# One core, adaLN block with linear attention and routed experts: the place of two transposes in TensorE's step

**Profiler page.** The page is one execution under the profiler, slowest core; times in us unless marked ns, Lnnn a source line. Parts: engine busy times, 40 slices in busy tenths (PEclk is TensorE's granted clock), DMA queues, the critical chain, the costliest instruction groups (busy, mean ns, idle before and its releaser), DMA issues.

```text
span 743.5 us, 34059 instructions
## 1 busy us (share of the span) xinstructions
PE 681.5 (92%) x10144; PEld 595.4 (80%) x10144; DVE 601.3 (81%) x2346; ACT 508.2 (68%) x1380; POOL 403.4 (54%) x745
## 2 busy tenths in 40 slices
PE   3997989999999999999999999999996299999992
PEld 1376878888888888888888888888885199999992
DVE  7755668888988888888988888898886578888882
ACT  1274667877877787787777778777763177777771
POOL 2223445555546555555555555565553257777795
PEclk9998899999999999999999999999998599999996
DMA  2245643443444344344344334433430645555440
GB/s 75 67 105 159 175 105 99 111 115 97 108 112 102 100 115 109 97 110 117 96 109 115 97 102 118 103 100 109 112 98 25 193 118 146 136 139 140 133 130 14
DMA packets 118838, 81.99 MB, mean 110 GB/s; under 512 B 15887, under 2 KB 113441, under 8 KB 118800
## 3 DMA queue, kind: packets, MB, share of 16 engines
q1 hardware_dynamic: 111840, 63.20, 34.4%
q0 software_dynamic: 6528, 17.72, 6.5%
q10 hardware_dynamic: 432, 0.61, 0.3%
HBM read 49.87 MB, written 32.15 MB: 110 GB/s over the span
## 4 chain that ended last, share of the span: by engine, by line
PE 73%; DVE 9%; issue 7%; DMA 4%; SPq 3%; ACT 1%; POOL 1%; DVEq 0%; POOLq 0%; ACTq 0%
PE ring L1143 9%; PE ring L992 8%; PE ring L984 8%; PE o_ps L1009 7%; PE f_ps L949 5%; PE f_ps L1109 4%; PE o_ps L1153 4%; PE f_ps L1153 4%; PE ring L1081 4%; PE o_ps L1002 3%; DVE scoresT L648 3%; PE m_ps L949 3%; PE m_ps L1016 2%; PE m_ps L1091 2%; PE m_ps L1018 2%
## 5 line engine op out<-in xcount | busy, mean ns | idle before, releaser
L648 DVE TENSOR_TENSOR scoresT<-ring,causal 128x512 f32<-128x512 f32 x256 | 158.3, 680 | 1.9 <-PE ring L984 1.9
L984 PE MATMUL ring<-qfT,kfT 64*128 64x128 f32 x2048 | 132.4, 279 | 0.0
L984 PEld LDWEIGHTS ring<-qfT,kfT 64*128 64x128 f32 x2048 | 120.1, 189 | 10.7 <-issue 10.7
L455 POOL TENSOR_TENSOR h_tmp<-xn,mod_bc 128x128 f32<-128x128 f32 x64 | 28.8, 450 | 170.0 <-DVE xn L773 128.1
L992 PE MATMUL ring<-stack,proj_st 96*128 96x128 bf16 x1024 | 97.3, 224 | 12.0 <-DMA stack<-parts_dram 7.6
L992 PEld LDWEIGHTS ring<-stack,proj_st 96*128 96x128 bf16 x1024 | 67.6, 100 | 32.0 <-DVE scoresT L648 18.0
L515 ACT ACTIVATE qfT<-ring 128x512 f32<-128x512 f32 x128 | 75.9, 594 | 20.7 <-PE ring L992 20.6
L478 POOL DMA_INDIRECT out_x<-spare,res_i x72 | 72.1, 1002 | 22.6 <-issue 19.5
L1009 PE MATMUL o_ps<-scoresT,vaug 128*32 128x128 f32 x2048 | 81.0, 275 | 0.0
L412 POOL DMA_INDIRECT dispatch<-stage,slot_i x64 | 65.7, 1027 | 24.5 <-issue 20.0
L522 ACT ACTIVATE kfT<-ring 128x512 f32<-128x512 f32 x128 | 70.0, 609 | 1.8 <-PE ring L992 1.4
(11 more groups left out here) (200 smaller groups left out, 1826.9 us busy)
## 6 DMA issues: line engine op xcount, KB each, us to landing
parts_dram<-parts SPq DMA_DIRECT2D x192, 64.0 KB
stack<-parts_dram SPq DMA_DIRECT2D x64, 192.0 KB, 3.0
stack<-parts_dram SPq DMA_DIRECT2D x64, 128.0 KB, 3.1
xt<-dispatch SPq DMA_DIRECT2D x36, 200.0 KB, 2.4
qfT<-dispatch SPq DMA_DIRECT2D x36, 200.0 KB, 2.5
x_in<-in_L_attn_x SPq DMA_DIRECT2D x64, 64.0 KB, 2.4
stack<-parts_dram SPq DMA_DIRECT2D x64, 64.0 KB, 3.2
w_sb<-in_L_ffn_w SPq DMA_DIRECT2D x16, 256.0 KB
```

Of the source, the lines that this page charges most:

```text
L648: v.tensor_tensor(scoresT[:, 4 * k:4 * k + 4, :], ring[:, (base + k) % 4, :].rearrange("p (j t) -> p j t", j=4), causal[:, None, :].to_bro ...
L984: last = mm(ring[:, (base + 2 * G + h) % 4, P * (j % 4):P * (j % 4) + P], kfT[rows, j, :], qfT[u % 2][rows, j, :], start=True, stop=True, ...
```

**Timings so far.**

| | before |
|---|---|
| median of 3 runs | 745.37 us |
| profiled execution | 745.27 us |
| its span | 743.5 us |
| mean granted TensorE clock | 0.967 |
| TensorE busy (matmul / weight load) | 681.5 us (92%) / 595.4 us (80%) |
| VectorE busy | 601.3 us (81%) |
| ScalarE busy | 508.2 us (68%) |
| GpSimd busy | 403.4 us (54%) |
| chain that ended last, by engine | PE 73%, DVE 9%, issue 7%, DMA 4%, SPq 3% |

**Reference program.**

```python
h = layernorm(x) * (1 + ca) + sa
q, k, v = split(h @ qkv_w + qkv_b)                  # per head: 8 wide
q_prime, k_prime = relu(q @ proj), relu(k @ proj)   # per head: 64 wide
context = q_prime . cumsum(k_prime (x) v)           # causal, along the sequence
norm    = q_prime . cumsum(k_prime)
x = x + ga * ((context / (norm + 1e-6)) @ out_w + out_b)
h = layernorm(x) * (1 + cb) + sb
e = argmax(h @ gate_w.T + gate_b + expert_bias)     # one expert for each token
x = x + gb * (relu(h @ w1[e] + b1[e]) @ w2[e] + b2[e])
```

**Change tried.** In TensorE's step the block under `exists(-1)`, a wait for ScalarE's copy of the sums of tile n-1 and two transposes, moves from behind the q, k, v matmuls of tile n+2 to ahead of them. `tp` is TensorE's transpose through the identity. Nothing else changes: the instructions, their operands and their semaphores are the same, and so are the programs of the other engines.

```diff
@@ -1009,6 +1009,12 @@
                             last = mm(dst(j), vaug[u % 4][:, at:at + WIN], scoresT[:, 8 * G + 4 * h + j % 4, :], start=False, stop=(h == 1),
                                       tile_position=(0, WIN * (j % 4)))
                     return last
+                if exists(-1):
+
+                    pe.wait_ge(s["o_copied"], n)
+                    for k in range(2):
+                        last = tp(o_ps[:, (2 + k) * P:(3 + k) * P], o_sb[(u - 1) % 2][:, k * P:(k + 1) * P])
+                    last.then_inc(s["oT_ready"], 1)
                 if exists(2):
 
                     pe.wait_ge(s["hT_done"], n + 3)
@@ -1018,12 +1024,6 @@
                     mm(m_ps[:, 2 * P:3 * P], hT[:, :], wqkv_sb[:, 2 * E:3 * E], start=True, stop=True).then_inc(s["qkv_ready"], 1)
                 if isinstance(n, int) and FIRST < n < 0:
                     spread(n)
-                if exists(-1):
-
-                    pe.wait_ge(s["o_copied"], n)
-                    for k in range(2):
-                        last = tp(o_ps[:, (2 + k) * P:(3 + k) * P], o_sb[(u - 1) % 2][:, k * P:(k + 1) * P])
-                    last.then_inc(s["oT_ready"], 1)
                 if exists(0):
                     pe.wait_ge(s["q_done"], 2 * n + 2)
                     pe.wait_ge(s["k_done"], 2 * n + 2)
```

**Estimate beforehand.** The prediction took TensorE to bound the attention stage, running nearly without gaps at about 7.9 us a tile. A loss of 17 us less 13 won back gave about +4 us, so 749 us, between 737 and 762.

**Effect.** Slower: a run takes 1.3% more time than it did.

| | before | changed |
|---|---|---|
| median of 4 runs each | 744.41 us (742.31 to 747.29) | 754.39 us (751.79 to 755.87) |
| ratio, 95% interval | | 1.0128 (1.0079 to 1.0177) |
| span of the profiled execution | 743.5 us | 753.9 us |
| mean granted TensorE clock | 0.967 | 0.968 |
| TensorE busy, matmul | 681.5 us | 690.2 us |

The account below looks back on a forecast made before the run.

Parts of the forecast that it names:

- its direction: Whole kernel: the loss looks slightly larger than the gain, about +4 us; slower by over 1% had 0.35.
- its loss: TensorE waiting for ScalarE's copy of the sums ahead of the transposes: 0.27 us a tile, 17 us over 64.
- what comes back: Sums turned sooner, so VectorE masks sooner and TensorE waits less for them: 0.15 to 0.25 us a tile, 10 to 16 us.
- nearly 0.4 us for the wait: TensorE, transposes ahead of q, k, v: it stands from 302.79 to about 303.18 until the copy is done.
- 17 less 13: Whole kernel: 17 us lost to the copy wait, 13 won back at the masks, about +4 us.
- within 1%: Whole kernel: time changes by less than 1% either way, chance 0.47.
- this floor: VectorE's first mask also needs the 14th of 32 score records, so near 305.0, against a start at 305.16.
- The way to a slower kernel: q, k, v reach ScalarE 0.4 us later, v's bias add holds the masks: 17 us stands, 762 us; no separate chance.
- The other way: Copy read with less delay and all 0.3 us won at the masks: about 737 us; no separate chance.
- less delay in reading the copy: TensorE's transposes reading ScalarE's copy: part of the case for about 737 us, no size of its own.

**Why the prediction was right in its direction and its loss, and wrong in what comes back.**

**The main cause.** TensorE's two transposes need ScalarE's copy of the sums, and that copy ends about 0.4 us after TensorE could have gone on. In the old order q, k and v filled this time; in the new one TensorE stands still for it, 0.26 us a tile on the mean. In the changed kernel a row shows it outright: the transposes' weight load is marked with 0.37 us of waiting for the copy. With that wait put alone ahead of q, k, v, and the transposes left behind them, the kernel took 767.72 us against 745.43. There the wait costs more than in the change (0.395 us a tile lost ahead of the scores, against 0.260): q starts 0.13 us after the copy's end, the transposes of the changed kernel 0.06 us after it. With the transposes between k and v, where q and k cover the copy, it took 741.28. So the wait is the loss, and the sooner turn is a small gain. The change brings both: 754.39 us against 744.41.

The Trainium skill, the page "PSUM — Partial Sum Buffer", section "Engine vs sequencer instructions", states that matmuls start and complete in program order. The trace agrees: q's matmul, whose input ScalarE had written by 305.34, starts at 307.29, behind the transposes at 307.01; even its weight load comes only at 307.18.

**The cost, as predicted.** The prediction took 0.36 us at three places of four in the loop, 0.27 us a tile, 17 us. Measured are 0.260 us a tile, 16.6 us. The scores came later by 0.345, 0.384 and 0.359 us at three places and sooner by 0.048 at the loop end, where the gap of the loop's own end covers the wait. That the two agree so closely is in part luck: the prediction's rows gave nearly 0.4 us for the wait, and its sum took 0.36 without saying why; with 0.39 it would have been 19 us. The row of the changed kernel shows 0.37 us of waiting.

**What comes back, the step that failed.** The prediction let 0.15 to 0.25 us a tile be won, 10 to 16 us, from VectorE reaching its masks sooner and TensorE waiting less for them. Won were 0.083 us a tile, 5 us. So the sum, 17 less 13, came to +4 us where 10 were measured; 754.39 us lies inside the range of 737 to 762, but within 1% had been given the best chance, 0.47, and 1.3% slower came, which had 0.35. Two things had been read wrongly:

- *How much sooner the masks start.* The turned sums reached VectorE 0.57 us sooner against the scores (0.13 us after their start before, 0.44 us ahead of it in the changed kernel; means worked out from the timelines). The first mask came only 0.11 us sooner, at 1.211 us in place of 1.324. First VectorE waited for ScalarE's k ahead of v's bias add (13.1 us in 37 tiles), then for the first scores, so that the first mask starts no sooner than 1.19 us after the scores at any place of the loop. The prediction had put this floor at 305.0, 1.12 us after the scores and 0.07 too low, and in its own rows, with the mask at 305.16, even that left just 0.16 us to win, not up to 0.25.
- *What the waits for the masks are worth.* The 0.31 us a tile that the table of waits shows is idle time of TensorE's weight loads, and most of it costs nothing. With the masks cut to half their length that idle time went from 18.4 to 0.6 us, about 0.36 us a tile, and the step got just 0.118 us shorter, the kernel 6 us faster (739.56 against 745.43). That is nearly all that shorter waits for the masks can give, and it is less than the prediction's 0.15 to 0.25. Most of the rest is waiting that TensorE then does elsewhere ahead of the natural keys (over some 50 tiles 5.5 us more before the gate matmul, 2.0 before the keys themselves), which start 3.28 us after the scores in all five kernels. By the timelines ScalarE's copy of the first query features, which they wait for, starts 2.63 us after the scores in every kernel and takes 0.59 us. This copy was not shortened by itself; ScalarE's copy of h2 and the gate matmul end close to it, and which of them would bind next stays open.

The sum with the measured terms is 16.6 us lost, 5.3 won behind the scores and 0.3 on the way to the next turn: 11 us by the trace, 10 us by the times. The prediction had 17 less 13.

**The rivals.** The way to a slower kernel, v's bias add holding the masks where they were, came half true: the bias add did wait for ScalarE, and the masks still came a little sooner. The other way, all 0.3 us won, 737 us, was out of reach, since that much was never there to win; and 17 less 19 would have been 743 us, so the prediction gives no working for the other 6, which less delay in reading the copy was to bring.

**What to carry to other kernels.**

Before moving an instruction ahead, look at what ends its wait: work that stands between a copy and its reader may be what hides the copy, and a move by less, just far enough that the copy is still covered, can keep the gain without the wait. A table of waits counts idle time, not time that comes back: find the next thing in that engine's program that waits for something else, and take only what is left behind it. Loop ends have gaps of their own, so price a change there apart from the other places.

**What the runs showed of the hardware that was not expected.**

In the kernel with the added wait, where three semaphore waits stand ahead of it, q started 0.13 us after the copy's end (304.97 to 305.10); in the changed kernel the transposes, with one wait, started 0.06 us after it (306.95 to 307.01).

VectorE's normalisation of a later tile has one shape and durations from 0.35 to 0.62 us. Groups between 100 and 500 us, the kernel before:

```profile
L700 DVE TENSOR_SCALAR xn<-x_in,mv,std 128x128 f32<-128x128 f32 x49 | 27.0, 552 | 1.8
```

and the kernel with short masks:

```profile
L700 DVE TENSOR_SCALAR xn<-x_in,mv,std 128x128 f32<-128x128 f32 x50 | 17.3, 346 | 1.8
```

In the kernel with short masks it runs ahead of GpSimd's indirect store of the tile (304.48, the store from 304.88 on). In the kernel before it runs inside the store:

```profile
307.23 1.02 POOL L412 DMA_INDIRECT dispatch<-stage,slot_i  x1 [0.32 <-issue]
...
307.73 0.54 DVE L700 TENSOR_SCALAR xn<-x_in,mv,std 128x128 f32<-128x128 f32 x1
```

and in the changed kernel too, but sooner after its start:

```profile
303.45 1.03 POOL L412 DMA_INDIRECT dispatch<-stage,slot_i  x1 [0.33 <-issue]
...
303.66 0.50 DVE L700 TENSOR_SCALAR xn<-x_in,mv,std 128x128 f32<-128x128 f32 x1
```

Where it begins decides where it ends (all tiles between 100 and 500 us, worked out from the starts and durations). Begun 0.04 to 0.05 us into the store, in 12 of 48 tiles of the changed kernel, it takes 0.35 us, as it does clear of the store. Begun 0.18 to 0.35 us into it, in the other 36, it ends 0.32 to 0.33 us before the store's end. Begun 0.43 to 0.56 us into it, in 48 of 49 tiles of the kernel before, it ends 0.02 to 0.03 us after the store's end; the 49th, begun 0.78 us into it, takes 0.35 us again. So the stretched ones look as if they had waited until 0.36 or 0.71 us into the store and then taken their 0.35 us; this is an estimate from these ends.

The Trainium skill, page "SBUF — State Buffer", section "SBUF: two separate sides", states that VectorE, in some of its modes, and GpSimd share a pair of ports, and that whichever starts first has the pair for its whole instruction. The waiting fits that, but not one hold over the whole 1.03 us of the store: 36 stretched operations end inside it. What the store does inside these 1.03 us no run shows, and none changed the overlap alone.
